# The place of the attention exponential on ScalarE, ahead of the copy of the attention output

## The edit

ScalarE's front work is split into three functions. In each period the exponential of the attention is called before the copies of slots F and G, and the other two parts after them, as before. Only the order within ScalarE's stream changes: each instruction keeps its waits and its signals.

```diff
--- before.py
+++ after.py
@@ -890,11 +890,12 @@
                 nc.scalar.activation(halves(pen[:, s, 0:N]), pair[s][:, :, 0:H2], ACT.Relu,
                                      bias=top_b[:, s, 7:8], scale=-1.0).then_inc(s_pen, 1)
 
-            def front_ops(p, fb):
+            def normalise(p, fb):
                 if p == HB_AT:
 
                     nc.scalar.activation(hb[:, 0:N], hT[:, fb, 0:N], ACT.Identity, bias=bn_bias[:],
                                          scale=bn_scale[:]).then_inc(s_hb, 1)
+            def attention_exp(p, fb):
                 if p in EXP_AT:
 
                     t = EXP_AT.index(p)
@@ -903,6 +904,8 @@
                         act.wait_ge(s_rinv, NT * fb + t)
                     nc.scalar.activation(prob[:, 0:N], att_sc[:], ACT.Exp, bias=neg_max[:],
                                          accum_out=row_sum[:]).then_inc(s_prob, 1)
+
+            def conv_step(p, fb):
                 if p == CONV_AT:
 
                     copied(act, front_no(fb, "y_cols1"))
@@ -921,10 +924,13 @@
                 before, m = steps(b, j, 2)
                 if before is not None:
                     weights(b, before, m)
+                if front is not None:
+                    attention_exp(place(j), front)
                 for slot in "FG":
                     copy_out(b, j, slot, front)
                 if front is not None:
-                    front_ops(place(j), front)
+                    normalise(place(j), front)
+                    conv_step(place(j), front)
                 if before is not None:
                     weights(b, before + 1, m + 1)
                 i, n = steps(b, j, 0)
```

## The computation

```python
h = _L0_tok_ref(x, W, b, gamma, beta)       # 5 taps, relu, normalised over the whole batch: (8, 746, 128)
h = h + _L0_attn_ref(_layernorm(h), ...)    # q = (x Wq + bq) * s ; softmax(q k^T) @ x
h = h + _L0_ffn_ref(_layernorm(h), ...)     # 3-tap position convolution, qkv, 8 heads:
#   logits = q k^T * s; top 16 keys of each query; softmax over those; weighted sum of v; projection
```

## The kernel as it stood

| | |
|---|---|
| time, median of 3 | 1470.95 us (1463.3 to 1471.75) |
| the profiled execution: own time, span | 1473.6 us, 1471.9 us |
| mean granted TensorE clock | 0.875 |
| TensorE matmul / VectorE / ScalarE / GpSimd busy | 75% / 79% / 68% / 17% |
| chain that ended last | PE 38%, DVE 18%, ACT 16%, issue 12% |
| `pen<-pair,top_b` (L890) | 384 times, 881 ns |
| `wT<-pair` (L881) | 384 times, 810 ns |

### Profiler output for the unedited kernel

One profiled execution on the slowest core, in us unless ns is written; L12 is line 12 of the kernel. 1 busy time (PEld: TensorE's weight loads), 2 busy tenths in 40 slices (PEclk: granted clock), 3 DMA queues, 4 the chain that ended last, 5 costly groups with the idle time before them and its releaser, 6 DMA issues.

```text
span 1471.9 us, 36705 instructions
## 1 busy us (share of the span) xinstructions
PE 1105.9 (75%) x12301; PEld 836.3 (57%) x12301; DVE 1157.4 (79%) x2007; ACT 994.5 (68%) x1675; POOL 245.1 (17%) x623
## 2 busy tenths in 40 slices
PE   6955577777787877777877877777877787787765
PEld 4633356655665666555655656655655565555544
DVE  1123689898889978998988988898989889898773
ACT  1144477777767867777767877777777877776554
POOL 0003100221013210221112110311122201321001
PEclk9988699789978989899979998899989989998767
DMA  2100000010001000101001010101001000100000
GB/s 76 31 0 20 32 15 18 23 45 26 14 18 50 18 27 13 39 28 30 18 14 45 18 30 18 42 18 30 18 23 45 22 17 18 50 18 27 14 13 12
DMA packets 36805, 37.93 MB, mean 26 GB/s; under 512 B 5048, under 2 KB 36472, under 8 KB 36600
## 3 DMA queue, kind: packets, MB, share of 16 engines
q1 hardware_dynamic: 36600, 35.31, 7.8%
HBM read 22.80 MB, written 12.49 MB: 24 GB/s over the span
## 4 chain that ended last, share of the span: by engine, by line
PE 38%; DVE 18%; ACT 16%; issue 12%; POOL 1%; ACTq 1%; DVEq 0%; POOLq 0%
PE pair L588 37%; ACT pen L890 8%; DVE rest L1028 7%; DVE top_a L1023 7%; DVE top_b L1034 3%; ACT wT L881 3%; ACT prob L904 2%; ACT stack L933 1%; PE pair L634 1%; POOL o_n L570 1%; ACT qf L857 0%; ACT yT L851 0%; DVE ln_stats L975 0%; ACT y2a L909 0%; ACTq L887 0%
## 5 line engine op out<-in xcount | busy, mean ns | idle before, releaser
L588 PE MATMUL pair<-stack 98*128 98x128 bf16 (+1 forms) x3072 | 535.0, 271 | 271.1 <-ACT pen L890 181.8
L588 PEld LDWEIGHTS pair<-stack 98*128 98x128 bf16 (+1 forms) x3072 | 300.5, 107 | 397.4 <-ACT pen L890 221.8
L881 ACT ACTIVATE wT<-pair 128x768 f32<-128x768 f32 x384 | 311.1, 810 | 262.0 <-PE pair L588 261.2
L1023 DVE MAX8 top_a<-pair 128x8 f32<-128x746 f32 x384 | 346.6, 936 | 174.1 <-PE pair L588 95.4
L588 PE MATMUL pair<-neg_big,pen 128*128 128x128 bf16 x2304 | 396.2, 240 | 0.0
L1028 DVE MATCH_REPLACE8 rest<-top_a,pair 128x746 f32<-128x746 f32 x384 | 352.2, 925 | 0.0
L1034 DVE MAX8 top_b<-rest 128x8 f32<-128x746 f32 x384 | 339.1, 925 | 0.0
L890 ACT ACTIVATE pen<-pair,top_b 128x746 bf16<-128x746 f32 x384 | 322.7, 881 | 10.1 <-DVE top_b L1034 1.2
L588 PEld LDWEIGHTS pair<-neg_big,pen 128*128 128x128 bf16 x2304 | 250.3, 109 | 41.6 <-issue 19.5
L561 POOL CAST shift<-top_a 128x2 bf16<-128x2 f32 x192 | 37.3, 194 | 972.7 <-DVE top_a L1023 917.2
L588 PE MATMUL pair<-wT,v_aug 128*32 128x128 f32 x4608 | 172.9, 307 | 6.6 <-ACT qf L857 5.7
(11 more groups left out here) (114 smaller groups left out, 1037.9 us busy)
## 6 DMA issues: line engine op xcount, KB each, us to landing
qk_parts<-parts SPq DMA_DIRECT2D x48, 192.0 KB, 1.9
stack<-qk_parts SPq DMA_DIRECT2D x128, 72.0 KB
stack<-qk_parts SPq DMA_DIRECT2D x128, 48.0 KB
stack<-qk_parts SPq DMA_DIRECT2D x128, 24.0 KB
x_sb<-in_x_dram SPq DMA_DIRECT2D x8, 375.0 KB
out_dram<-res SPq DMA_DIRECT2D x8, 320.0 KB
out_dram<-res SPq DMA_DIRECT2D x8, 53.0 KB
W_rows<-in_L_tok_W_dram SPq DMA_DIRECT2D x1, 320.0 KB, 2.9
```

The source lines that it names most:

```text
L588: return nc.tensor.matmul(o, lhsT=l, rhs=r, start=start, stop=stop, skip_group_check=True)
L881: nc.scalar.activation(wT[:, (i // GROUP) % 2, :, i % GROUP, :].rearrange("p (f k) q -> p f k q", f=2), pair[2][:, :, 0:3 * P].rearrange(" ...
L1023: apart(nc.vector.max(top_a[:, s, :], pair[s][:, :, 0:H2])).then_inc(s_ta, 1)
```

## A guess before measuring

ScalarE was taken to set the period's end where the change acts. 36 periods x 0.36 us gave 13 us, less about a quarter for the lower clock, so 10 us: 1461 us, range 1450 to 1472.

## Measured

New time over old: 0.9745, so faster.

| | before | after |
|---|---|---|
| time, median | 1469.31 us (1463.3 to 1471.75, 4 runs) | 1431.98 us (1431.29 to 1433.46, 4 runs) |
| ratio | | 0.9745, 95% interval 0.9711 to 0.978 |
| span of the profiled execution | 1471.9 us | 1429.8 us |
| mean granted TensorE clock | 0.875 | 0.898 |

The change made the kernel 2.5% faster, 37 us where 10 us were forecast. The two spans differ by more, 42.1 us, since the profiled execution of before took 1473.6 us, longer than any of the four in the table.

What follows compares the result with a forecast made beforehand.

Steps and rivals of the forecast that it cites:

- The direct gain: On ScalarE, the exponential fills 0.66 us of idle time; 0.36 us won in each of 36 periods, 13 us.
- the rival: TensorE, with shorter gaps, gets the lower clock in more following periods: about 1478 us; slower by over 1% had chance 0.08.
- The quarter: Periods at TensorE's lower clock gain nothing, as masked scores come later; mean clock 0.875, so 13 us becomes 10 us.
- a slow period: A following period granted TensorE's lower clock loses about what two or three periods win.
- The first front: Its 5 exponentials, with no main work beside them, wait for neg_max anyway and the copy comes later: nothing counted.

## Afterwards

### Why the prediction was wrong

The forecast was 1461 us, in a range from 1450 to 1472; the kernel took 1431.98 us. The direction was right, the size was off by a factor of nearly four.

**The direct gain was right.** The prediction said that the exponential moves into ScalarE's idle time of 0.66 us, and that 0.36 us of it are won in each period that has both an exponential and a copy, since the second wT then waits for TensorE. The trace after shows this wait (0.24 us) and a pair of periods of 12.09 us where an undisturbed one took 12.44 us before. Over 28 such periods 11.2 us were won, 0.40 us each, and 3.2 us more in the eight behind which a new pass of the loop over the sequences begins or the loop ends; against the old order with dummy passes on TensorE, where these 28 ran at a granted clock of 1.00 as they did after the change, the gain is 10.2 us, 0.36 us each. These 14.4 us alone would have put the kernel at 1470.95 - 14.4 = 1456.6 us (an estimate from the forecast's own starting time), inside the range.

**The step that failed is the clock.** The prediction took off a quarter of the direct gain, from 13 to 10 us, for periods at the lower clock, and named the clock only as a way to a slower kernel: shorter gaps, so the lower level granted more often. The sum took the share of slow periods as fixed, and the rival moved it the wrong way. The quarter was off too: the periods with the exponential ran at a mean clock of 0.984 before, none of the 28 below 0.93, so there was hardly anything to take off, and no run shows that such a period gains nothing at the lower clock, which was the author's estimate. And a slow period was priced at what two or three periods win, some 0.7 to 1.1 us, which no run shows; it cost 1.5 us (7.52 us in place of 6.02 us). The main cause of the measured outcome is the reverse of the rival: TensorE was idle for less time in the periods with an exponential, and was then granted a clock of 1.00 throughout 26 of the 28 periods behind them, before the change throughout 10. Before, 17 of the 28 took more than 7 us, with a mean clock of 0.831 over the 28; after, none did, at 0.981, and their sum fell from 192.4 to 169.3 us. These 23.1 us are more than twice the direct gain, though the instructions of these periods and their order are unchanged.

**What shows that it is the clock, by way of the idle time.** In each period with an exponential and a copy TensorE was idle for 1.68 to 1.76 us before, and for 1.41 to 1.48 us after. With ScalarE's order as before, and TensorE's idle time in the periods of the exponential filled with dummy passes, the kernel took 1440.66 us against 1466.26 us, with a clock of 1.00 in all 28 periods behind, though the periods with the exponential were as long as before. Six small passes in each of these periods, about as much as the change itself took out, were enough for 1445.1 us against 1466.48 us, at a mean clock of 0.948 behind. With the new order and an extra ScalarE copy, which put TensorE's idle time at 1.64 us, the kernel took 1468.61 us at a mean clock of 0.799 behind, and with dummy passes in that idle time 1440.0 us at 0.972. Where the new order kept its idle time nearly in sum, but in two pieces, 1.07 and 0.27 us, the periods behind stayed fast (6.02 us on average, at a clock of 1.00), so it is not the reason that the transposes of the exponential's result now follow TensorE's other work without a break. That kernel took 1441.52 us; its loss of some 10 us lies where one pass of the loop ends, and is left unexplained. Left open too is what picks the periods that fall: before, 11 of the 28 were not slow, behind the same idle times as the 17.

**The first front was counted as nothing**, and no run shows otherwise. The main work began at 156.7 us before and at 153.9 us after, 2.8 us earlier. But 1.5 us of this were there already at the first exponential (95.44 and 93.97 us), up to which the two kernels run the same instructions, and the two kernels with the old order and dummy passes, which leave the first front as it was, began it at 154.9 and 156.9 us. So the start moves by 2 us on its own.

### What to carry to other kernels

Where TensorE's granted clock is below 1 on average (0.875 here), list the stretches in which it falls, and read TensorE's idle time in the period ahead of each: here a third of a microsecond of it, which could be filled without making its own period longer or shorter (12.44 us for the pair, with and without the six passes), took the next ones over 7 us from 17 of 28 to one. A reordering on another engine has then two terms, the wait that it removes and the clock that TensorE gets back, and the second was the larger here (23 against 11 us). A few dummy passes in TensorE's idle time, with the order left alone, tell the two apart in one run (25.6 us less here).

### What the runs showed of the hardware

- About 0.3 us of TensorE's idle time in a period of 6.1 to 6.5 us went with another granted clock behind it: with 1.68 to 1.76 us of it 17 of 28 periods behind took over 7 us (mean clock 0.831), with 1.64 us 19 (0.799), with 1.41 to 1.48 us none (0.981), with 1.35 to 1.43 us one (0.948), and with 1.34 us in two pieces none (1.00). It is no sharp line: with 0.74 us three of the 28 still took 6.47 to 6.53 us (0.972).
- A slow stretch cost 1.5 us, some five times the 0.3 us of idle time whose removal ended most of them: in the kernel before the granted clock was 0.50 from about 716.1 to 719.6 us, and that period took 7.52 us, where the one at 703.66, at a clock of 1.00, took 6.02 us.
- Added work made the kernel faster: 25 dummy passes in each period with an exponential and a copy took 25.6 us off the whole, 6 passes 21.4 us.
- Where the slow periods went is not the same at all places: the eight just behind the start of a pass of the loop, or behind its end, grew from 58.9 to 62.5 us in the kernel after, at a mean clock of 0.750 against 0.811.
